# A vision tower on eight cores: mix products per pair, group steps on a tighter schedule, and another order of the scan's output

## Chip, cores and metric

One Trainium2 chip, all 8 cores, one launch. Each core takes 8 of the 64 images and all weights. The time is that of the slowest core in device microseconds; the launch is one program, and the weights stream in once per execution on every core.

## The reference

Three stages; x is cut into 64 patches n of 768 values (pairs of patches below), 64 images b.

```python
q = einsum('bnf,nfd->bnd', flat, Wq) + bq      # k, v likewise, weights of their own for each patch
scores = einsum('bnd,cnd->nbc', q, k) / sqrt(192)
attn = einsum('nbc,cnd->bnd', softmax(scores), v)        # over images, per patch
att = layernorm(attn) * ln_g + ln_b + flat @ p1_w + p1_b
h = ((((att @ w0 + b0) @ w1 + b1) @ w2 + b2) @ w3 + b3) @ w4 + b4
h = softmax(h + att @ p2_w + p2_b, axis=2)
h = concat([cls_tok, h], axis=1)                           # 65 tokens
# state-space layer, on layernorm(h): 192 channels x 16 states, scanned along the tokens
state = exp(-delta * lam) * state + delta * B;  y = state * C;  h = h + y @ Wout.T + bout
# layernorm, round to int8, @ int8 weight_t, * 0.0002, + bias; h = h + that
```

## The kernel before

The chain w0 to w4 is linear, so the kernel folds it once (`fold_all`): w3t with w4, then w2t, w1t, w0t, each with the product before it. One fold is six blocks of six products, PSUM banks in turn, each copied by ACT (`fold_copied`). Then the 64 patches go through in 32 pairs n. For a pair, PE computes k (all 64 images) and q (the core's own 8) in three parts (`kq`: two halves of k as they land, then all of q), and v in three parts (`values`, one pair later), both in float32, each float32 product as two records. `turn` turns k and q, DVE adds biases, `score` makes the scores, DVE and ACT weigh them (`weigh`), `place` turns the probabilities, which ACT copies to probT.

Weights come on SP's queue (L350 to L381) into a ring of three slots (kq halves of 1152 KB, v halves of 576 KB). For n >= 3 SP waits until PE has finished the pair whose slot it fills (L365, L371). For each n the order is x (every second n), kq(n), v(n-1), then bv where a group begins. At n = 2 SP waits for the third fold and the product weff, since the slot and wout's place hold fold matrices (L360, L362). Before the loop SP issues w4, w3t in two halves by columns, eight small loads, w2t, w1t, w0t and p1t.

Eight pairs make a group of 16 tokens x 8 images = 128 rows; a first group holds only the class token. When a group's last pair has its probabilities, `mix` multiplies them with v: first three quadrants, 12 records, then the last one. `own` adds the projection of the core's own patches; ACT copies it (L726). Then come: center (DVE L895, POOL the deviation), attn_turn, project, soften (softmax, and layer norm, resid on DVE L920), token_turn, step_size (step, B and C; C stays in PSUM, bank ps_mix, B is copied to b_rep by ACT L747), split (delta in three bf16 parts), stack (ACT L757 and DVE L941 bring the parts to partitions for the replication), and seven batches of 2, 4, 4, 4, 4, 4, 2 tiles of 128 channel-states: spread (PE replicates delta with bf16 products), scan_input (DVE L961), decay (ACT L767, exponentials), scan (DVE L969), read_states (DVE L979, times C, written in (t b) order), output (PE, L606, y with Wout into ps_o, after an identity product with resid that opens the bank). Last quantise, quant_turn, ffn, finish, and the store on ACT's queue (L808).

The order of everything is written by hand: `schedule()` makes one list, ORDER, and each engine walks the list and does its own part of each step. `group_hooks` cuts a group's steps into hooks, 29 for a full group, empty ones among them; six hooks fit into a pair (one after each part of kq and of v). The steps of batch i are spread over hooks: scan and read two later (SCAN_LAG), output two later again. After the last pair all hooks of the last group follow each other.

Of the kernel before, what the change touches and what calls it, by code (L numbers as in the profile page):

```python
# [13 lines left out]
ACT = mybir.ActivationFunctionType  # L14
# [29 lines left out]
CLASS_AT = 3  # L44
SCAN_LAG = 2
SCAN_TILES = BANK // (max(GROUP_PAIRS) * 2 * OWN)
assert sum(GROUP_PAIRS) == NPAIR and max(GROUP_PAIRS) * 2 * OWN <= 128 and not any(n % 2 for n in GROUP_PAIRS)
# [34 lines left out]
def group_hooks(g):  # L82
# [15 lines left out]
def schedule():  # L98
# [3 lines left out]
    for n in range(NPAIR + 1):  # L102
        if n == CLASS_AT:
            waiting += group_hooks(GROUPS[0])
        for part in range(3):
            if n < NPAIR:
                order.append(("kq", part, n))
# [4 lines left out]
            if part == 2 and n - 1 in ends:  # L112
                order.append(("mix", 0, ends[n - 1]))
            if part == 2 and n < NPAIR:
                order.append(("copy_kq", 0, n))
                if n + 1 in ends:
                    order.append(("copy_own", 0, ends[n + 1]))
            if waiting and n < NPAIR:
                order += waiting.pop(0)
        for part in range(3):  # L120
            if n:
                order.append(("v", part, n - 1))
            if part == 0 and n < NPAIR:
# [3 lines left out]
            if part == 1 and n < NPAIR:  # L127
                order.append(("score", 0, n))
            if part == 2 and n - 1 in ends:
                order.append(("mix", 1, ends[n - 1]))  # L130
                if n < NPAIR:
                    waiting += group_hooks(ends[n - 1])
            if waiting and n < NPAIR:
                order += waiting.pop(0)
    for hook in waiting + group_hooks(GROUPS[-1]):
        order += hook
# [19 lines left out]
def vit_tower(nc, a, out):  # L156
    with ExitStack() as ctx:
# [31 lines left out]
        identb = sb("identb", [128, 128], BF16)  # L189

# [31 lines left out]
        b_rep = sb("b_rep", [128, MMAX])  # L222
# [54 lines left out]
        C_AT = BANK - D  # L277
# [7 lines left out]
        w3_loaded = [sem(f"w3_loaded{i}") for i in range(2)]  # L285
# [30 lines left out]
        on_grid = sem("on_grid")  # L316
# [857 lines left out]
```

## Time and profile before

| | us |
|---|---|
| median of 3 runs | 483.36 |
| lowest, highest | 480.03, 483.62 |
| profiled execution, own time | 481.98 |
| its span, slowest core (5) | 480.1 |
| spans of the eight cores | 476.7 to 480.1 |

Busy shares on core 5: PE 82%, weight loads 61%, DVE 30%, ACT 22%, POOL 5%. The kernel reads 138.12 MB. The span runs from a core's first instruction to its last; the own time lies 1.9 us above it. "Idle before" in a row is the time in which the engine stood still ahead of the instruction, with what released it. All float32 products of PE carry two records each. L386 and L490 are the helpers of all products and of `turn`; such rows are told apart by their tiles.

### The profile page before, as it was taken

Reading aid. Unit: us, or ns where it says so; the run is one execution under the profiler, and the core shown is the slowest. Engines: PE = TensorE matmul, PEld = TensorE weight load, DVE = VectorE, ACT = ScalarE, POOL = GpSimd, SP = SyncE. Lnnn points to the kernel's source line nnn. Section 1 sums busy time; section 2 is a strip of 40 time slices with the busy share of each in tenths; the row PEclk is TensorE's granted clock in tenths of the full one; section 3 lists DMA queues with packets and bytes.
Section 4 is the critical chain, followed back from the end, with each engine's and each line's share of the span. In section 5 each row is a group of like instructions: output and inputs, shape, how many; then the busy total and the mean of one; then the engine's idle time right before and its main releaser. Section 6 shows DMA issues by size and latency. Waiting matters only on the chain.

```text
span 480.1 us, 10924 instructions; the slowest of 8 cores (476.7 to 480.1 us)
## 1 busy us (share of the span) xinstructions
PE 391.5 (82%) x4520; PEld 293.1 (61%) x4520; DVE 142.2 (30%) x383; ACT 104.9 (22%) x356; POOL 26.0 (5%) x94
## 2 busy tenths in 40 slices
PE   0699999798875979997759699997596999968473
PEld 0699977575644656865546477775454777745462
DVE  3000011132200318920102159311012594102395
ACT  1011111143110126311101164111011540201450
POOL 0000010000100010000000200000002000000100
PEclk9899999799987989998969789999697899969578
DMA  6999999999999999999999999999999999970000
GB/s 196 264 317 335 316 328 324 331 335 321 331 336 330 331 333 331 336 329 319 336 329 331 334 334 324 341 330 317 339 342 331 325 336 321 333 240 4 1 1 8
DMA packets 25030, 139.22 MB, mean 290 GB/s; under 512 B 2883, under 2 KB 5718, under 8 KB 16406
## 3 DMA queue, kind: packets, MB, share of 16 engines
q1 hardware_dynamic: 24390, 138.13, 87.6%
q8 instruction: 37, 0.61, 0.5%
q10 hardware_dynamic: 592, 0.40, 0.3%
q14 instruction: 11, 0.09, 0.1%
HBM read 138.12 MB, written 0.40 MB: 288 GB/s over the span
## 4 chain that ended last, share of the span: by engine, by line
PE 38%; DMA 29%; SPq 22%; DVE 4%; ACT 3%; issue 3%; POOL 1%; POOLq 0%; ACTq 0%; DVEq 0%
DMA ring<-in_wkq 27%; PE ps_w L386 13%; PE ps_kq L386 10%; SPq L368 8%; PE ps_o L386 7%; SPq L374 6%; PE ps_v L386 5%; SPq L357 4%; SPq L380 3%; DMA bffn_bc<-in_bffn 3%; ACT d_stack L757 2%; PE ps_att L386 1%; DVE work L979 1%; DVE work L969 1%; SPq L345 1%
## 5 line engine op out<-in xcount | busy, mean ns | idle before, releaser
L386 PE MATMUL ps_kq<-ring,xring 128*8 128x96 f32 (+1 forms) x2304 | 132.7, 307 | 49.4 <-DMA ring<-in_wkq 49.1
L386 PEld LDWEIGHTS ps_kq<-ring,xring 128*8 128x8 f32 (+1 forms) x2304 | 96.8, 117 | 72.5 <-issue 65.0
L386 PE MATMUL ps_v<-ring,xring 128*64 128x192 f32 x768 | 84.9, 344 | 0.0
L873 DVE TENSOR_TENSOR kT_sb<-ps_att,p 96x256 f32<-96x256 f32 x32 | 13.4, 420 | 179.9 <-PE ps_att L490 179.9
L386 PEld LDWEIGHTS ps_v<-ring,xring 128*64 128x64 f32 x768 | 47.5, 139 | 20.8 <-issue 13.3
L386 PE MATMUL ps_o<-wout,work 128*128 128x192 f32 (+1 forms) x240 | 42.2, 340 | 3.5 <-DVE work L979 3.5
L767 ACT ACTIVATE work<-ps_w,neglam 128x128 f32<-128x128 f32 (+1 forms) x120 | 32.5, 349 | 30.0 <-DVE work L961 29.9
L386 PEld LDWEIGHTS ps_o<-wout,work 128*128 128x128 f32 (+1 forms) x240 | 32.4, 173 | 7.4 <-DVE work L979 4.8
L969 DVE TENSOR_TENSOR_SCAN work<-work 128x544 f32<-128x544 f32 (+3 forms) x35 | 32.9, 939 | 0.0
L719 ACT ACTIVATE probT<-ps_att 128x16 f32<-128x16 f32 x32 | 5.9, 186 | 116.9 <-PE ps_att L386 116.9
L386 PE MATMUL ps_w<-ring 128*128 128x192 f32 x72 | 15.3, 382 | 15.9 <-DMA ring<-in_w3t 11.6
L979 DVE TENSOR_TENSOR work<-work,ps_mix 128x512 f32<-128x512 f32 (+3 forms) x35 | 27.7, 791 | 0.3
L708 ACT ACTIVATE prob<-ps_att,smax 40x64 f32<-40x64 f32 x32 | 9.9, 309 | 75.0 <-DVE smax L884 74.7
L386 PEld LDWEIGHTS ps_w<-ring 128*128 128x128 f32 x72 | 14.7, 232 | 16.1 <-issue 16.1
L697 ACT ACTIVATE kq_sb<-ps_kq 128x288 f32<-128x288 f32 x32 | 13.2, 413 | 42.3 <-PE ps_kq L386 42.3
L961 DVE TENSOR_TENSOR work<-ps_w,b_rep 128x512 f32<-128x512 f32 (+3 forms) x35 | 18.0, 515 | 11.0 <-PE ps_w L386 10.6
L1077 POOL COPY xown<-xring 128x96 f32<-128x96 f32 x32 | 8.3, 289 | 216.7 <-DMA xring<-in_x 151.1
L386 PE MATMUL ps_w<-d_stack,stack_spread 96*128 96x128 bf16 (+1 forms) x120 | 12.6, 226 | 6.8 <-ACT d_stack L757 5.8
L490 PE MATMUL ps_att<-ident,kq_sb 128*96 128x128 f32 x96 | 17.2, 289 | 0.5 <-ACT kq_sb L697 0.5
L386 PEld LDWEIGHTS ps_w<-d_stack,stack_spread 96*128 96x128 bf16 x120 | 7.9, 105 | 12.1 <-issue 11.4
L490 PEld LDWEIGHTS ps_att<-ident,kq_sb 128*96 128x96 f32 x96 | 9.1, 128 | 9.8 <-issue 6.0
L386 PEld LDWEIGHTS ps_att<-pick,prob 40*64 40x64 f32 x128 | 7.0, 149 | 12.5 <-issue 9.9
(145 smaller groups left out, 326.7 us busy)
## 6 DMA issues: line engine op xcount, KB each, us to landing
ring<-in_wkq SPq DMA_DIRECT2D x64, 1152.0 KB, 27.5
ring<-in_wv SPq DMA_DIRECT2D x64, 576.0 KB, 27.7
xring<-in_x SPq DMA_DIRECT2D x16, 768.0 KB, 28.4
ring<-in_w3t SPq DMA_DIRECT2D x2, 1152.0 KB, 11.8
work<-in_w2t SPq DMA_DIRECT2D x1, 2304.0 KB, 18.1
wout<-in_w1t SPq DMA_DIRECT2D x1, 2304.0 KB, 24.1
wout<-in_wout SPq DMA_DIRECT2D x1, 2304.0 KB, 14.4
ring<-in_w SPq DMA_DIRECT2D x1, 576.0 KB, 4.8
```

The source lines that it names most:

```text
L357: sp.dma_start(xring[:, slot:slot + 2, :, :, :].rearrange("p n k e c -> p (n k e c)"), a["x"][i]).then_inc(x_loaded[i % XRING], 16)
L368: sp.dma_start(ring[:, at:at + PIECE], a["wkq"][n, i]).then_inc(kq_loaded[n % RING][i], 16)
L374: sp.dma_start(ring[:, at + i * PIECE // 2:at + (i + 1) * PIECE // 2], a["wv"][n - 1, i]).then_inc(v_loaded[(n - 1) % RING][i], 16)
L380: sp.dma_start(bv_ring[0:g.M, g.g % 2, :], a["bv"][OWN * (g.t0 - 1):OWN * (g.t0 - 1) + g.M, :]).then_inc(bv_loaded[g.g % 2], 16)
L386: return nc.tensor.matmul(o, l, r, start=start, stop=stop, skip_group_check=True)
L490: last = nc.tensor.transpose(ps_att[0:DH, i * 128:(i + 1) * 128], kq_sb[:, i * DH:(i + 1) * DH], ident[:, :])
L697: fn(kq_sb[:, :], ps_kq[:, 0:D + DH], ACT.Copy).wait_op(kq_done, n + 1, "sem-ge").then_inc(kq_copied, 1)
L767: last = fn(segments(a_buf, g, j, j + 1)[:, :, 1:], ps_w[i % 3][:, (j - j0) * g.M:(j - j0 + 1) * g.M].rearrange("p (b t) -> p b t", t=g.T) ...
L873: v.tensor_tensor(kT_sb[:, :, :, :].rearrange("p h e c -> p (h e) c"), ps_att[0:DH, 0:256].rearrange("p (i c) -> p i c", c=NB), bk[:, n, : ...
L961: v.tensor_tensor(in_tiles(segments(db_buf, g, j0, j1)[:, :, 1:]), rep, b, ALU.mult).wait_op(rep_ps, g.b0 + i + 1, "sem-ge").then_inc(inpu ...
L969: v.tensor_tensor_scan(h_buf[:, j0 * w:j1 * w], a_buf[:, j0 * w:j1 * w], db_buf[:, j0 * w:j1 * w], 0.0, ALU.mult, ALU.add).wait_op(decay_r ...
L979: v.tensor_tensor(y_buf[:, j0 * g.M:j1 * g.M].rearrange("p (j t b) -> p j b t", t=g.T, b=OWN), in_tiles(segments(h_buf, g, j0, j1)[:, :, 1 ...
```

## The change

- **Start.** The small loads go to ACT's queue, ahead of its table load. w3t comes in three pieces of two chunks j (6144 contiguous bytes a row; before 1536). The first fold (`first_fold`) loops over chunks j outside and the six output blocks inside, two blocks per bank. ACT's three operations on lam stand behind the first fold's copies.
- **SP's order.** kq(2) is issued after the first fold (fold_ps 6); then v(1), the wait for the third fold, wout, the wait for weff, v(2). At the end v(30) is issued ahead of kq(31).
- **Last pairs.** v(30) is computed before kq(31); the q products of kq(31) are split over both halves; v(31) in parts of 3, 1 and 2 chunks around turn and score.
- **Mix per pair.** Each pair's mix product (two records) comes by itself, two pairs behind; the product with crow that opens OWN_COLS moves from `own` to the group's first mix. copy_own comes one part earlier.
- **Tighter hooks.** 23 in place of 29 per full group: fewer empty ones, and output one hook behind the read (OUTPUT_LAG = 1). The class group's hooks begin at pair 4, not 3.
- **Order of the scan's output.** y is written in (b t) order, ps_o's rows too; resid enters through by_row, a permutation made once by DVE, in the place of the identity; the store's DRAM side is rearranged. C is copied to SBUF with B in one copy (bc_rep). The replication is as before: three bf16 parts.
- **POOL.** carry() of a full group comes at center, not at split.

```diff
@@ group_hooks
-        hooks += [["center"]] + 2 * wait + [["attn_turn"], ["project", "soften", "step_bias"]] + 2 * wait
+        hooks += [["center"]] + 0 * wait + [["attn_turn"], ["project", "soften", "step_bias"]] + 1 * wait
-    hooks += [["token_turn"], ["step_size", "split"]] + wait + [["stack"]]
-    for i in range(g.nb + SCAN_LAG + 2):
-        step = [("spread", i), ("scan", i - SCAN_LAG), ("decay", i), ("read", i - SCAN_LAG), ("output", i - SCAN_LAG - 2)]
+    hooks += [["token_turn"], ["step_size", "split"]] + 0 * wait + [["stack"]]
+    for i in range(g.nb + SCAN_LAG + OUTPUT_LAG):
+        step = [("spread", i), ("scan", i - SCAN_LAG), ("decay", i), ("read", i - SCAN_LAG),
+                ("output", i - SCAN_LAG - OUTPUT_LAG)]
-    hooks += [["quantise"]] + 3 * wait + [["quant_turn"], ["ffn", "finish"], ["store"]]
+    hooks += [["quantise"]] + 2 * wait + [["quant_turn"], ["ffn", "finish"], ["store"]]
@@ schedule, the last pair (final = 31)
+    for part in range(3):
+        order.append(("v", part, final - 1))
+        if part == 1:
+            order.append(("place", 0, final - 1))
+            order.append(("mix", 0, final - 2))
+        hook()
+    order.append(("copy_v", 0, final - 1))
+    order.append(("kq", 0, final))
+    hook()
+    order.append(("mix", 0, final - 1))
+    order.append(("kq", 1, final))
+    order.append(("copy_kq", 0, final))
+    order.append(("v", 0, final))
+    order.append(("turn", 0, final))
+    order.append(("v", 1, final))
+    order.append(("score", 0, final))
+    order.append(("v", 2, final))
+    order.append(("copy_v", 0, final))
+    order.append(("place", 0, final))
+    order.append(("mix", 0, final))
@@ SP
-            for i in range(2):
-                cols = slice(i * KT // 2 * 128, (i + 1) * KT // 2 * 128)
-                sp.dma_start(w3t[:, :, cols], a["w3t"][:, :, cols]).then_inc(w3_loaded[i], 16)
-            for dst, src in small:
-                sp.dma_start(dst, src).then_inc(small_loaded, 16)
+            for i in range(3):
+                chunks = slice(2 * i, 2 * i + 2)
+                sp.dma_start(w3t[:, chunks, :], a["w3t"][:, chunks, :]).then_inc(w3_loaded[i], 16)
...
+                if n == NPAIR - 1:
+                    load_values(n - 1)
+                if n < NPAIR:
+                    if n == RING - 1:
+                        sp.wait_ge(fold_ps, KT)
+                    elif n >= RING:
+                        sp.wait_ge(kq_done, n - RING + 1)
...
+                if n not in (0, RING, NPAIR - 1):
+                    load_values(n - 1)
                 if n == RING - 1:
                     sp.wait_ge(fold_ps, 3 * KT)
                     sp.dma_start(wout[:, :, :], a["wout"]).then_inc(wout_loaded, 16)
                     sp.wait_ge(weff_ps, 1)
+                    load_values(n)
@@ PE
+            def first_fold():
+                for j in range(KT):
+                    if j % 2 == 0:
+                        pe.wait_ge(w3_loaded[j // 2], 16)
+                    for i in range(KT):
+                        last = mm(ps_w[i // 2][:, i % 2 * D:(i % 2 + 1) * D], w3t[:, j, i * 128:(i + 1) * 128], w4[:, j, :],
+                                  j == 0 and i % 2 == 0, j == KT - 1)
...
+            def mix(n):
+                g = GROUP_OF[n]
+                q, side = divmod(n - g.p0, 2)
+                if n == g.p0:
...
+                    mm(ps_mix[0:g.M, OWN_COLS], quads[:, 0:g.M], crow[:, :], True, False)
...
+                pe.wait_ge(placed, n + 1)
+                last = mm(ps_mix[QUAD * q:QUAD * (q + 1), 0:D + 1], probT[:, 2 * q + side, :], v_sb[:, 2 * q + side, :], False,
+                          side == 1).wait_op(v_copied, n + 1, "sem-ge")
...
-                    mm(ps_o[0:g.M, 0:D], ident[0:g.M, 0:g.M], resid[0:g.M, :], True, False)
+                    mm(ps_o[0:g.M, 0:D], by_row[:, :], resid[0:g.M, :], True, False)
@@ ACT
+            for dst, src in small:
+                act.dma_start(dst, src).then_inc(small_loaded, 16)
-                fn(b_rep[:, 0:g.M], ps_w[2][:, 0:g.M], ACT.Copy).wait_op(bc_ps, 2 * g.g + 1, "sem-ge").then_inc(bc_ready, 1)
+                fn(bc_rep[:, cols], ps_w[2][:, cols], ACT.Copy).wait_op(bc_ps, g.g + 1, "sem-ge").then_inc(bc_ready, 1)
-                    act.dma_start(out[OWN * n.t0:OWN * n.t0 + n.M, :], o_sb[0:n.M, :]).then_inc(stored, 16)
+                    act.dma_start(out[OWN * n.t0:OWN * n.t0 + n.M, :].rearrange("(t b) d -> b t d", b=OWN),
+                                  o_sb[0:n.M, :]).then_inc(stored, 16)
@@ DVE
-                v.tensor_tensor(y_buf[:, j0 * g.M:j1 * g.M].rearrange("p (j t b) -> p j b t", t=g.T, b=OWN),
+                v.tensor_tensor(y_buf[:, j0 * g.M:j1 * g.M].rearrange("p (j b t) -> p j b t", t=g.T, b=OWN),
```

## Rows read from the trace of the kernel before

**Rows 1.** First line of the page.

```profile
span 480.1 us, 10924 instructions; the slowest of 8 cores (476.7 to 480.1 us)
```

**Rows 2.** The page's DMA digits, slices of 12 us, and one DMA issue.

```profile
DMA  6999999999999999999999999999999999970000
...
ring<-in_w3t SPq DMA_DIRECT2D x2, 1152.0 KB, 11.8
```

**Rows 3.** Stretches: PE, PEld, DVE, ACT, POOL busy; then clock, DMA share, GB/s.

```profile
6.00:14.00 8.00, 2.36 (x7) 2.39 (x8) 0.34 (x1) 0.00 (x0) 0.00 (x0) 1.00 0.85 250
14.00:18.00 4.00, 3.22 (x18) 2.92 (x17) 0.00 (x0) 0.00 (x0) 0.00 (x0) 1.00 0.97 166
18.00:56.00 38.00, 34.56 (x215) 33.18 (x216) 1.12 (x5) 6.08 (x20) 0.00 (x0) 0.96 1.00 324
...
68.00:422.00 354.00, 303.12 (x3937) 218.58 (x3933) 109.16 (x305) 80.33 (x281) 20.83 (x72) 0.91 1.00 330
...
428.00:434.00 6.00, 5.95 (x72) 4.13 (x72) 0.00 (x0) 0.59 (x2) 0.00 (x0) 0.50 0.25 104
434.00:441.00 7.00, 6.79 (x73) 4.17 (x71) 1.02 (x5) 1.16 (x4) 0.00 (x0) 0.97 0.01 2
441.00:461.00 20.00, 11.47 (x56) 9.14 (x56) 11.17 (x27) 9.11 (x29) 2.76 (x8) 0.59 0.00 0
```

**Rows 4.** Waits of SP's queue: us in total, times, longest.

```profile
SPq L365 <- PE ps_kq L386: 73.8, 18, 8.6
...
SPq L360 <- PE ps_w L386: 21.9, 1, 21.9
```

**Rows 5.** DMA issues from 377 to 383 us: median us to landing.

```profile
ring<-in_wkq SPq DMA_DIRECT2D x2, 1152.0 KB, 23.4
```

**Rows 6.** One group of PE's records by form, whole span: busy us, mean ns.

```profile
L386 PE MATMUL ps_o<-wout,work 128*128 128x192 f32 x192 | 38.6, 343 | 3.5 <-DVE work L979 3.5
```

**Rows 7.** SP's last issues, kq31, then v30 and v31: ns, starts, latency.

```profile
L368 SPq DMA_DIRECT2D ring<-in_wkq x2: 328/540/752, 401.6 to 402.0; - x2
DMA to landing us min/median/max: 22.7/24.3/25.9
...
L374 SPq DMA_DIRECT2D ring<-in_wv x4: 327/381/729, 405.6 to 413.4; - x4
...
DMA to landing us min/median/max: 19.1/21.9/24.8
```

**Rows 8.** Timeline of the last pairs: start, us, instruction.

```profile
428.05 2.19 PE L386 MATMUL ps_kq<-ring,xring 128*64 128x192 f32 x12 [1.42 <-DMA ring<-in_wkq]
...
434.01 0.70 PE L490 MATMUL ps_att<-ident,kq_sb 128*96 128x128 f32 x3
...
435.45 0.40 PE L386 MATMUL ps_att<-kT_sb,qT_sb 96*8 96x64 f32 x8
...
437.02 0.19 ACT L719 ACTIVATE probT<-ps_att 128x16 f32<-128x16 f32 x1
...
440.86 0.42 DVE L895 SCALAR_TENSOR_TENSOR attn<-bv_ring,ps_mix 128x192 f32<-128x192 f32 x1 [4.57 <-PE ps_mix L386]
```

**Rows 9.** Groups of DVE's instructions by form, whole span: busy us, mean ns.

```profile
L979 DVE TENSOR_TENSOR work<-work,ps_mix 128x512 f32<-128x512 f32 x20 | 21.5, 1077 | 0.1
L961 DVE TENSOR_TENSOR work<-ps_w,b_rep 128x512 f32<-128x512 f32 x20 | 13.5, 674 | 2.5 <-PE ps_w L386 2.1
```

**Rows 10.** Timeline of the last group's scan loop, and the store.

```profile
459.06 1.49 PE L386 MATMUL ps_o<-wout,work 128*128 128x192 f32 x4
...
460.34 0.63 PE L386 MATMUL ps_w<-d_stack,stack_spread 96*128 96x128 bf16 x4
...
460.96 1.26 DVE L969 TENSOR_TENSOR_SCAN work<-work 128x544 f32<-128x544 f32 x1
...
463.63 1.26 DVE L969 TENSOR_TENSOR_SCAN work<-work 128x544 f32<-128x544 f32 x1
...
478.18 0.34 ACTq L808 DMA_DIRECT2D tower_out<-o_sb  x1
```

More of the change, by code:

```diff
@@ L43 @@
 GROUP_PAIRS = (8, 8, 8, 8)
-CLASS_AT = 3
+CLASS_AT = 4
 SCAN_LAG = 2
+OUTPUT_LAG = 1
 SCAN_TILES = BANK // (max(GROUP_PAIRS) * 2 * OWN)
-assert sum(GROUP_PAIRS) == NPAIR and max(GROUP_PAIRS) * 2 * OWN <= 128 and not any(n % 2 for n in GROUP_PAIRS)
+assert set(GROUP_PAIRS) == {8} and sum(GROUP_PAIRS) == NPAIR and max(GROUP_PAIRS) * 2 * OWN <= 128 and not any(n % 2 for n in GROUP_PAIRS)
 class Group:
@@ L101, in schedule, with hook @@
     ends = {g.last: g for g in GROUPS if g.np}
-    for n in range(NPAIR + 1):
+    final = NPAIR - 1
+    def hook():
+        if waiting:
+            order.extend(waiting.pop(0))
+    for n in range(final):
         if n == CLASS_AT:
@@ L111, in schedule @@
                 order.append(("place", 0, n - 1))
-            if part == 2 and n - 1 in ends:
-                order.append(("mix", 0, ends[n - 1]))
-            if part == 2 and n < NPAIR:
+            if part == 1 and n + 1 in ends:
+                order.append(("copy_own", 0, ends[n + 1]))
+            if part == 2:
                 order.append(("copy_kq", 0, n))
[L116 to L119, printed above, removed]
+                if n > 1 and n - 2 not in ends:
+                    order.append(("mix", 0, n - 2))
+            hook()
         for part in range(3):
@@ L126, in schedule @@
                 order.append(("copy_v", 0, n - 1))
-            if part == 1 and n < NPAIR:
+            if part == 1:
                 order.append(("score", 0, n))
             if part == 2 and n - 1 in ends:
[L130 to L136, printed above, removed]
+                order.append(("mix", 0, n - 1))
+                waiting += group_hooks(ends[n - 1])
+            hook()
+    last = ends[final]
+    for part in range(3):
+        order.append(("v", part, final - 1))
+        if part == 1:
+            order.append(("place", 0, final - 1))
+            order.append(("mix", 0, final - 2))
+        hook()
+    order.append(("copy_v", 0, final - 1))
+    order.append(("kq", 0, final))
+    hook()
+    order.append(("mix", 0, final - 1))
[9 more added lines that the diff above has]
+    order.append(("mix", 0, final))
+    for steps in waiting + group_hooks(last):
+        order += steps
     return order
@@ L454, in kq @@
                         pe.wait_ge(kq_copied, n)
+                chunks = range(part * KT // 2, (part + 1) * KT // 2) if n == NPAIR - 1 else range(KT) if part == 2 else ()
                 if part < 2:
@@ L460, in kq @@
                                k == 0, k == KT - 1)
-                else:
-                    for k in range(KT):
+                if chunks:
+                    for k in chunks:
                         x = xring[:, n % (2 * XRING), k, :, :]
```

117 lines of the change are left out of this document (54 added, 63 removed).

## The prediction

> **What bounds the kernel now.** I read the spans of the eight cores first: 476.7 to 480.1 us [rows 1], so the cores do the same thing, and core 5, the slowest, stands for them. Then the page's second part and its queue lines [rows 2], under the page's busy shares. PE is busy 82%, which looks like the bound, but the line to see is the one under it: the DMA engines are at nine tenths from the second slice to the 36th, and move about 330 GB/s. The table by stretches [rows 3] says it sharply: from 68 to 422 us DMA share 1.00 at 330 GB/s. So the kernel is a stream of weights with work hidden under it, and three places are left in which time can be won: the start of the stream, the work between its last bytes and the centring of the last group (440.86), and the 39 us behind that in which DMA is at 0. In the middle only a queue that runs dry would cost anything. How far is it from dry? SP's waits for slots [rows 4] (L365, 73.8 us) look alarming, but SP runs ahead: the transfers issued in the worst burst, after group work had held PE up, landed 23.4 us after issue [rows 5]. That lead is the cover of the whole middle.
>
> The profiled execution took 481.98 us for a span of 480.1, so 1.9 us lie around it. I sum against 481.98; the median of the three runs shown is 483.36, 1.4 us more, and I add that at the end.
>
> **The start.** w3t came in 1536-byte pieces (three of six column blocks of each row) and now comes in thirds of two whole chunks, 6144 bytes a piece, the size of x's. The eight small loads go from SP's queue to ACT's. From 6 to 14 us the engines moved 250 GB/s, from 14 to 18 us 166, later 324 to 330 [rows 3]. Lost: 8 x (330-250)/330 = 1.9 us, and 4 x (330-166)/330 = 2.0 us. The first stretch is w3t's: issued ahead of the small loads, it landed 11.8 us later in the median [rows 2]; the second is that of the small loads behind it. I give back 1.6 of the 1.9 us, nothing of the 2.0, since the small bytes and pieces are the same. Bounds: 0 (another cause of the slow start) and 3.9.
> The Trainium skill (DMA: Bandwidth & Descriptors, "Issuing engines are not separate DMA queues") says that loads begun by several engines run on the same 16 DMA engines and that this saves issue time only. No row of before shows loads from two queues at the start. By that rule the second stretch keeps its 2.0 us.
>
> PE's fold begins its second matrix earlier: SP also issues kq(2) already after the first fold (fold_ps 6), no longer after the third. Both are worth nothing to the stream: SP's longest wait there, 21.9 us at L360 [rows 4], passed while the share stood at 1.00 (18 to 56 us [rows 3]). A dry queue there had been the price, and there was none. ACT's three lam operations move behind the first six copies, off that path.
>
> **The middle.** Hooks per group go from 29 to 23, six of them per pair: 4.8 pairs become 3.8. A group's 48 output records are 9.7 us of PE (38.6 over four [rows 6]); own, mix, projection, step and replication products are about as much again, so I take 20 us with the gaps, as an estimate. Per pair that is 20/3.8 - 20/4.8 = 1.1 us more, over 3.8 pairs 4 us more backlog. The lead shrinks from 23.4 to about 19 us, so 0. The mix products are the same 16 records per group, spread over pairs; carry() moves ahead of the centring on POOL, busy 5% of the span; the class group starts a pair later; bv's loads stay where they were. All 0: the stream hides them. Without that cover the 4 us would show in each of three bursts.
>
> **The last pairs.** Before, kq31's halves landed at 401.6 + 22.7 = 424.3 and 402.0 + 25.9 = 427.9, v30 by 406.0 + 24.8 = 430.8, v31 at 413.4 + 19.1 = 432.5 or little later [rows 7]. Behind 428.05 PE did half of kq31, its 48 q records, all of v30, turn, score, v31 (24 records, 2.17 us), and the last four mix records: 12.8 us until DVE's L895 at 440.86 [rows 8]. Now SP sends v30 ahead of kq31; each has the place of the bytes that landed there, so v30 lands by 424.3, kq31 by 427.9 and 430.8, v31 by some 433. Behind 430.8 (PE ends the first half of kq31, q products included, at 428.05+3.2 = 431.2): half of kq31 at the low clock 2.2 + 1.05 = 3.2 us, to 434.4. There the clock is up (0.50, then 0.97 [rows 3]). v31's first 12 records take 1.2, from the start of the turn to the score's 1.4 (434.01 to 435.45), from the score to the last probT copy and the mix 2.0 (435.45 to 437.2, and the hand-over), the mix 0.6: 439.6, less 0.3 for a turn at the high clock: I take 439.3, a gain of 1.5 us. Bounds: with the high clock throughout 438.0 (gain 2.8); with the low one throughout 441.6 (loss 0.7). The queue is deep enough for the new order: v30's own wait (v27 done) is the one it had at 405.6, and kq31 behind it goes out 4 us later than at 401.6, still more than 20 us ahead.
>
> **The scan loop of the last group.** read_states (L979) wrote y with a step of eight floats; now y is (b t) as the states are, C comes from SBUF, and a permutation matrix in the place of the identity puts resid into that order at the same cost (same two records). For the price I have two rows of one shape [rows 9]: L979 with 512 elements 1077 ns, L961, also a product of two tensors, one of them in PSUM, with contiguous runs, 674 ns. I take 0.67 us. In the loop of the last group [rows 10] DVE is the bound: scan, input, read, 2.67 us a step (460.96 to 463.63). A read of 512 is on it five times (0.4 shorter, of which I count 0.34 from start to start, since the engine overlaps a start with the end before it): four steps x 0.34 + 0.4 for the last, + 0.1 for the first, short one = 1.9 us. The last short read hides under output(5) on PE, whose 12 records (2.23 us) stand at the end as before, so OUTPUT_LAG of one saves nothing itself. Bounds: 0 (the step isn't the cause) and 2.1. PE's share per step at the high clock, about half of 3.6 us (below), stays under 2.33.
> Costs: bc_rep is one copy of 256 columns that waits for both products, 0.1 us. The last store now has [8][16] rows on the DRAM side. Before, 1.6 us lay between its issue (478.18 + 0.34 [rows 10]) and the end of the span. Between 0 and as much again; most of that is latency, and 96 KB at 330 GB/s are 0.3 us, so I take 0.2.
> The Trainium skill (DMA: Bandwidth & Descriptors, "Why a DMA increments its semaphore by 16 and not by 1") says that a DMA runs on the largest number of engines, at most 16, that divides the slowest dimension of both sides: 128 gave 16, 8 would give 8. It speaks against this edit; no row of before shows a store of that form. By it the moving part would double, +0.3 in place of +0.2.
>
> **Sum.** 1.6 + 1.5 + 1.9 - 0.1 - 0.2 = 4.7 us. 481.98 - 4.7 = 477.3, and with the 1.4 us to the median 478.7 (-0.96%).
>
> **Rivals.** (a) The start gives nothing back, as the time of the small loads moves into w3t's. For: the same pieces on the same engines. Against: the small loads stood behind w3t in one queue. 480.3. Much the same, 480.6, if the read keeps its 1.08 us since C or the states set it: that would be "the change doesn't do what it says". Against that: L961.
> (b) More is won: the small loads hide beside w3t (2.0 more), and PE holds the high clock in the last pairs (1.3 more): 475.4. For: the low clock of 428 to 434 came in the wait for kq31, and v30's products now stand in that wait. Against: v30 lands by 424.3, and 3.7 us of waiting are left.
> (c) The low clock in the scan loop. From 441 to 461 PE was granted 0.59, and at the low clock four output records took 1.49 us and four replication ones 0.63 [rows 10], so a step of eight and four is 3.6 us. Now output(0) stands ahead of spread(4) in PE's order, so DVE would wait for PE. It decides if the clock isn't up by output(1), some 461 us. Four steps of 3.6 against 2.67: +3.7 in place of -1.9, 484.3. Against: with PE no less busy the clock came up at this very point before.
> (d) Slower: the queue runs dry. If the packed hooks held PE back by more than the 23.4 us of lead, each further us would be lost in all of three bursts. All of a group's 20 us at once, on top of 8.6 that SP waited for a slot at most [rows 4], would be 28.6, 5.2 us past the lead: 3 x 5.2 - 4.7 = +10.9, 494.3. Against: the hooks can't be packed into less than 3.8 pairs, each of 2304 + 1152 + 384 KB, which the stream brings in 11.9 us.
>
> **Chances.** The forecast 0.58, with its own range 477.0 to 480.5; (a) both forms 0.18; (b) 0.15; (c) 0.05; (d) 0.04. The range of 8 in 10 takes (a) and (b) in: 475.0 to 482.4. One per cent, about what a measurement of this kernel can tell from no change, is at 478.5: just under half of the forecast's chance and all of (b)'s lie below it, faster 0.44; slower is (d), 0.04, and a little for a (c) that costs twice as much: 0.05; the rest 0.51.
>
> **What the profile would show.** Start: 6 to 14 us above 300 GB/s. Middle: share 1.00 to 420 us; below 0.95 anywhere means (d). End of the stream: the last ring transfer some 1.6 us earlier, L895's counterpart 3 us earlier. Scan: the read of 512 elements at 0.67 us and steps of 2.33; a step of 3 us or more means (c). The prediction is wrong if the time falls by over 8 us (a stream that got faster in its middle), or not at all.

## The result, and the profile after

The changed kernel takes 474.99 us (median of 4 runs, 474.71 to 476.41), the kernel before, run beside it, 481.72 us (4 runs, 480.03 to 483.62): ratio 0.9863, 95% interval 0.9836 to 0.989, so 6.7 us less. Its profiled execution took 476.41 us for a span of 474.9; before, 481.98 for 480.1. The two executions differ by 5.2 us of span, and this is what can be accounted for. In some executions the cores of one die run over 1% longer at a lower granted clock; those are left out of all ratios here, but not out of the medians.

The page of the changed kernel: first line, clock, DMA digits and GB/s of the 40 slices, and w3t's issue.

```profile
span 474.9 us, 10965 instructions; the slowest of 8 cores (469.9 to 474.9 us)
...
PEclk9989999899997998999778899999789899999558
DMA  7999999999999999999999999999999999980000
GB/s 196 271 326 329 321 336 330 325 332 332 332 330 330 337 326 338 329 332 334 333 325 332 338 328 340 330 332 331 327 332 331 345 335 333 329 285 25 1 1 8
...
ring<-in_w3t SPq DMA_DIRECT2D x3, 768.0 KB, 12.6
```

The slowest core is now core 0. The DMA digits are those of [rows 2] but for the first and the 36th, 7 and 8 for 6 and 7: a little more at the start, and a stream that fills the same slices. The stretches, columns as in [rows 3]:

```profile
6.00:14.00 8.00, 1.87 (x6) 1.91 (x7) 0.49 (x2) 0.29 (x1) 0.00 (x0) 1.00 1.01 283
14.00:18.00 4.00, 4.00 (x17) 4.00 (x16) 0.00 (x0) 0.00 (x0) 0.00 (x0) 1.00 0.95 179
18.00:56.00 38.00, 35.20 (x220) 33.77 (x219) 1.12 (x5) 5.96 (x20) 0.00 (x0) 0.96 1.00 323
...
68.00:422.00 354.00, 305.05 (x3947) 218.35 (x3943) 103.84 (x305) 82.43 (x282) 21.03 (x73) 0.94 1.00 332
...
428.00:434.00 6.00, 5.36 (x91) 3.66 (x87) 0.19 (x1) 0.41 (x1) 0.00 (x0) 1.00 0.10 37
434.00:441.00 7.00, 4.17 (x36) 2.29 (x32) 2.84 (x11) 1.92 (x7) 1.00 (x4) 0.96 0.00 0
441.00:461.00 20.00, 13.85 (x59) 11.78 (x60) 13.23 (x26) 10.04 (x31) 0.86 (x3) 0.50 0.01 1
```

Against [rows 3]: the first two stretches moved 283 and 179 GB/s for 250 and 166; the middle is the same; and from 428 to 434 us the granted clock is 1.00 where it was 0.50. The middle had its lead, too. SP's queue waited for slots about as it had [rows 4], longest 8.7 us, and the wait for folds fell from 21.9 to 8.9 us:

```profile
SPq L398 <- PE ps_kq L419: 74.9, 21, 8.7
SPq L369 <- PE ps_v L419: 69.5, 18, 7.3
...
SPq L405 <- PE ps_w L419: 8.9, 1, 8.9
```

The timeline of the last pairs, to the centring of the last group (the counterpart of [rows 8]):

```profile
427.61 1.81 PE L419 MATMUL ps_kq<-ring,xring 128*64 128x192 f32 x36 [0.58 <-DMA ring<-in_wkq]
...
430.38 1.81 PE L419 MATMUL ps_kq<-ring,xring 128*64 128x192 f32 x36 [0.64 <-DMA ring<-in_wkq]
...
432.12 1.20 PE L419 MATMUL ps_v<-ring,xring 128*64 128x192 f32 x12
...
434.38 0.40 PE L419 MATMUL ps_att<-kT_sb,qT_sb 96*8 96x64 f32 x8
...
436.81 0.42 DVE L944 SCALAR_TENSOR_TENSOR attn<-bv_ring,ps_mix 128x192 f32<-128x192 f32 x1 [1.59 <-PE ps_mix L419]
```

A half of kq31 with its 24 q records now takes 1.81 us; before, 12 records alone took 2.19 [rows 8]. The centring (L944) is at 436.8, 4.0 us earlier. The last group's scan loop and the store, for [rows 10]:

```profile
453.94 1.28 DVE L1018 TENSOR_TENSOR_SCAN work<-work 128x544 f32<-128x544 f32 x1
...
456.32 1.28 DVE L1018 TENSOR_TENSOR_SCAN work<-work 128x544 f32<-128x544 f32 x1
456.45 2.42 PEld L419 LDWEIGHTS ps_o<-wout,work 128*128 128x128 f32 x8 [0.57 <-DVE work L1026]
456.45 2.93 PE L419 MATMUL ps_o<-wout,work 128*128 128x192 f32 x8 [0.31 <-DVE work L1026]
...
458.70 1.28 DVE L1018 TENSOR_TENSOR_SCAN work<-work 128x544 f32<-128x544 f32 x1
...
472.18 0.62 ACTq L854 DMA_DIRECT2D tower_out<-o_sb  x1
```

And DVE's groups, for [rows 9]:

```profile
L1026 DVE TENSOR_TENSOR work<-work,bc_rep 128x512 f32<-128x512 f32 x20 | 13.7, 683 | 0.1
L1010 DVE TENSOR_TENSOR work<-ps_w,bc_rep 128x512 f32<-128x512 f32 x20 | 13.5, 674 | 10.1 <-PE ps_w L419 10.1
```

A scan starts every 2.38 us (453.94, 456.32, 458.70); it was 2.67.

Cut into stages, each by its first or last event on the slowest core. The second pair of columns is another chip (core 3 of each kernel; its runs are told in experiment 5). Of the changed kernel its core 1 was as slow, 468.3 us: last landing at 425.3, 4.6 us to the centring, 16.0 to the first scan.

| stage, us | before (core 5) | after (core 0) | before, 2nd chip | after, 2nd chip |
|---|---|---|---|---|
| start to last landing in the ring | 433.6 | 433.0 | 427.2 | 426.3 |
| last landing to centring | 7.3 | 3.8 | 6.9 | 3.8 |
| centring to the group's first scan | 15.7 | 15.6 | 15.7 | 15.6 |
| first scan to quantise's statistics | 16.8 | 15.1 | 16.8 | 15.1 |
| statistics to the store's issue | 4.8 | 4.7 | 4.5 | 4.7 |
| store's issue to the end | 1.9 | 2.7 | 1.9 | 2.8 |
| span | 480.1 | 474.9 | 473.0 | 468.3 |

### The profile page after: what moved, and what is told of

It reads as the page before. It is cut to its first block, busy times and chain, and to the rows that moved or that the text cites. A ratio compares the mean times of both kernels' runs of the same rounds, so it can differ in the third digit from the quotient of the medians.

```text
span 474.9 us, 10965 instructions; the slowest of 8 cores (469.9 to 474.9 us)
## 1 busy us (share of the span) xinstructions
PE 392.0 (83%) x4520; PEld 292.8 (62%) x4520; DVE 135.2 (28%) x384; ACT 106.8 (22%) x356; POOL 25.4 (5%) x94
## 2 busy tenths in 40 slices
DMA packets 23862, 139.22 MB, mean 293 GB/s; under 512 B 2867, under 2 KB 4166, under 8 KB 15238
## 4 chain that ended last, share of the span: by engine, by line
DMA 39%; PE 38%; SPq 7%; DVE 7%; issue 3%; ACT 3%; POOL 2%; ACTq 1%; POOLq 0%; DVEq 0%
DMA ring<-in_wkq 33%; PE ps_w L419 13%; PE ps_kq L419 9%; PE ps_o L419 7%; DMA bffn_bc<-in_bffn 5%; PE ps_v L419 5%; SPq L401 3%; SPq L413 2%; DVE work L1018 2%; ACT d_stack L803 2%; PE ps_mix L419 2%; SPq L372 2%; PE ps_att L419 1%; DVE work L1026 1%; PE ps_att L533 1%
## 5 line engine op out<-in xcount | busy, mean ns | idle before, releaser
L419 PE MATMUL ps_kq<-ring,xring 128*8 128x96 f32 (+1 forms) x2304 | 124.3, 298 | 35.5 <-DMA ring<-in_wkq 35.2
L419 PEld LDWEIGHTS ps_kq<-ring,xring 128*8 128x8 f32 (+1 forms) x2304 | 93.4, 114 | 54.7 <-issue 47.8
L419 PE MATMUL ps_o<-wout,work 128*128 128x192 f32 (+1 forms) x240 | 44.1, 348 | 1.9 <-DVE work L1026 1.7
L419 PEld LDWEIGHTS ps_o<-wout,work 128*128 128x128 f32 (+1 forms) x240 | 34.0, 179 | 5.8 <-DVE work L1026 4.3
L1010 DVE TENSOR_TENSOR work<-ps_w,bc_rep 128x512 f32<-128x512 f32 (+3 forms) x35 | 18.0, 515 | 23.0 <-PE ps_w L419 23.0
L419 PE MATMUL ps_mix<-v_sb,probT 128*32 128x193 f32 x64 | 17.3, 354 | 1.7 <-ACT v_sb L749 1.3
L1026 DVE TENSOR_TENSOR work<-work,bc_rep 128x512 f32<-128x512 f32 (+3 forms) x35 | 18.3, 523 | 0.3
L419 PE MATMUL ps_att<-kT_sb,qT_sb 96*8 96x64 f32 x256 | 13.0, 220 | 2.3 <-issue 1.6
## 6 DMA issues: line engine op xcount, KB each, us to landing
ring<-in_w3t SPq DMA_DIRECT2D x3, 768.0 KB, 12.6
```

Source lines behind the costliest of these rows:

```text
L419: return nc.tensor.matmul(o, l, r, start=start, stop=stop, skip_group_check=True)
L1010: v.tensor_tensor(in_tiles(segments(db_buf, g, j0, j1)[:, :, 1:]), rep, b, ALU.mult).wait_op(rep_ps, g.b0 + i + 1, "sem-ge").then_inc(inpu ...
L1026: v.tensor_tensor(y_buf[:, j0 * g.M:j1 * g.M].rearrange("p (j b t) -> p j b t", t=g.T, b=OWN), in_tiles(segments(h_buf, g, j0, j1)[:, :, 1 ...
```

## The experiments

The experiments are three sets of four kernels (1 to 4, 5 to 7, 8 to 10), each set on a chip of its own with runs of the kernel before beside them; medians are compared within a set only. The second set's chip is the "2nd chip" of the tables. The kernel before had 476.41 us in the first set, 475.68 in the second, 479.05 in the third. The first set has no run of the changed kernel unaltered; experiment 3 stands in for it. Each diff is against the changed kernel unless it says otherwise.

**1. The last pairs as before** (e1), to see how much of the gain is theirs.

```diff
-    for n in range(final):
+    for n in range(NPAIR):
...
-                if n == NPAIR - 1:
-                    load_values(n - 1)
...
-                for k in ((0, 1, 2), (3,), (4, 5))[part] if n == NPAIR - 1 else (2 * part, 2 * part + 1):
+                for k in (2 * part, 2 * part + 1):
```

> The changed kernel with the last two pairs as before the change (kq31 issued ahead of v30, v30 computed behind kq31, the q products of kq31 in one part, v31 in three equal parts). Theory A (the new order takes v30's products out of the path and keeps TensorE's clock at its high level): the low clock comes back at about 425 us, and from the last weights' landing to the centring of the last group it takes 6 to 7 us where the changed kernel takes 3.8; the time is 2.5 to 3.5 us above the changed kernel's, so about 478 us. Theory B (the gain came from the stream's end, not from the order): landing to centring stays near 4 us and the time within 1 us of 475.

Measured: 472.91 us (6 runs), 0.9914 [0.9882, 0.9945] of before, and 1.8 us above experiment 3 (471.13, [0.9799, 0.9924]), whose stages are those of the changed kernel. The two intervals overlap, so it is the traces that decide. Last landing to centring took 5.7 to 7.3 us on the eight cores, as before. Two stretches around the last landing (425.7) on its slowest core, core 1:

```profile
417.00:423.00 6.00, 3.35 (x35) 2.25 (x34) 0.00 (x0) 0.18 (x1) 0.00 (x0) 0.70 0.70 253
423.00:429.00 6.00, 5.99 (x81) 3.86 (x73) 0.88 (x4) 0.72 (x2) 0.00 (x0) 0.73 0.08 30
```

And core 1 of the changed kernel on the second chip (last landing at 425.3):

```profile
417.00:423.00 6.00, 5.37 (x82) 3.86 (x75) 0.36 (x2) 1.16 (x4) 0.00 (x0) 1.00 0.51 201
423.00:429.00 6.00, 5.81 (x89) 3.50 (x77) 0.88 (x4) 1.02 (x3) 0.00 (x0) 1.00 0.03 10
```

Before the bytes end, the old order leaves PE 3.35 us of work in six on this core, the new one 5.37, and the clock fell in the first and not in the second. That pair is a wide one: from 8.7 to 2.7 us ahead of the last landing PE was busy 2.8 to 4.1 us on this run's cores, 2.9 to 5.0 in the kernel before, 2.6 to 5.4 in the changed one, so the busy time doesn't separate the two orders. Over the 18 us around the last landing (14 before it, 4 after) the time at the low clock was 3.4 to 6.8 us on each of this run's eight cores, and 0.0 on 79 of the 80 cores of the ten profiles with the new order (the other had 0.04 us). The kernel before varies from core to core. On its five cores without any in its two profiles the landing stood 4.4 to 4.5 us from the centring; on the eleven others, with 3.4 to 10.2 us of low clock, 5.2 to 7.3. With the new order it was 3.6 to 3.8 us on 71 cores and 4.1 to 4.7 on nine. So on most cores the order itself is worth 4.5 - 3.8 = 0.7 us, and the clock that it keeps up the rest, 7.3 - 4.5 = 2.8 us on the slowest core.

What PE did before the clock fell comes nearer to a reason, without showing it. From 14 us ahead of the last landing to 1 us behind it, PE's longest pause was 1.9 to 3.2 us on the 19 cores (this run and before's two profiles) on which the clock fell, begun ahead of the fall on 18 of them; it was 1.6 to 1.7 on four of the five others, and with the new order 0.6 to 1.9. But 2.4 us once did no harm in either order.

**2. Plain store rows** (e2): the device stores ps_o's rows as they lie and the host puts them in order. What it leaves out is the (b t) to (t b) rearrangement on the chip.

```diff
-                    act.dma_start(out[OWN * n.t0:OWN * n.t0 + n.M, :].rearrange("(t b) d -> b t d", b=OWN),
-                                  o_sb[0:n.M, :]).then_inc(stored, 16)
+                    act.dma_start(out[OWN * n.t0:OWN * n.t0 + n.M, :], o_sb[0:n.M, :]).then_inc(stored, 16)
```

> The changed kernel with the last edit of the store undone: each group's rows go out in the order in which they stand in the tile, 128 plain rows, and the host lays them out. Theory A (the rearranged side of the store put it on half the DMA engines and made its issue longer): issue 0.34 us in place of 0.62, from the issue's start to the span's end 1.9 us in place of 2.7, time 0.8 us below the changed kernel's. Theory B (the 2.7 us are chance of one execution): 2.7 us again and no change.

Measured: 469.99 us (4 runs), 0.9852 [0.9809, 0.9895]. From the store's issue to the end of each span it took 1.9 to 2.0 us, against 2.7 to 2.9 in every profile with the rearranged store. On core 4, whose span is 468.4:

```profile
466.48 0.34 ACTq L854 DMA_DIRECT2D tower_out<-o_sb  x1
```

The issue is 0.28 us shorter (0.34 for 0.62), the flight behind it 0.5 us: 468.4 - 466.48 - 0.34 = 1.6 for 474.9 - 472.18 - 0.62 = 2.1. The rearranged store costs 0.8 us.

**3. The old hooks** (e3): CLASS_AT 3, OUTPUT_LAG 2, and the empty hooks of before, 29 for a group.

```diff
-CLASS_AT = 4
+CLASS_AT = 3
...
-OUTPUT_LAG = 1
+OUTPUT_LAG = 2
...
-        hooks += [["center"]] + 0 * wait + [["attn_turn"], ["project", "soften", "step_bias"]] + 1 * wait
+        hooks += [["center"]] + 2 * wait + [["attn_turn"], ["project", "soften", "step_bias"]] + 2 * wait
...
```

> The changed kernel with the hooks as before the change: 29 for a full group, output two hooks behind the read, the class group from pair 3. Theory A (the spacing is hidden under the stream): from 100 to 400 us the engines move the same 332 to 333 GB/s, the scan loop of the last group takes the same 15.1 us, the time is within 1 us of the changed kernel's. Theory B (closer steps let the stream run faster in its middle, 330 to 332 GB/s, by freeing ring slots earlier): 330 to 331 GB/s comes back and the time is 1 to 2 us higher.

Measured: 471.13 us (4 runs), 0.9862 [0.9799, 0.9924]. First scan to statistics 15.1 us on every core, and 336 GB/s from 100 to 400 us, as in the changed kernel. By the traces the tighter hooks did nothing, either way; the interval alone, 3 us to each side, could not say so.

**4. The old start** (e4): the small loads on SP's queue and w3t in two halves by columns.

```diff
-            for i in range(3):
-                chunks = slice(2 * i, 2 * i + 2)
-                sp.dma_start(w3t[:, chunks, :], a["w3t"][:, chunks, :]).then_inc(w3_loaded[i], 16)
+            for i in range(2):
+                cols = slice(i * KT // 2 * 128, (i + 1) * KT // 2 * 128)
+                sp.dma_start(w3t[:, :, cols], a["w3t"][:, :, cols]).then_inc(w3_loaded[i], 16)
+            for dst, src in small:
+                sp.dma_start(dst, src).then_inc(small_loaded, 16)
...
```

> The changed kernel with the loads of the start as before the change: the eight small loads on SP's queue behind w3t, w3t in two halves by columns with pieces of 1536 bytes; the first fold still runs over chunks outside, and waits for both halves. Theory A (the start is worth what the table by stretches shows, 0.16 MB by 18 us on the slowest core, up to 1 MB by 40 us on others): the stream's end 0.5 to 2 us later, the time 0.5 to 2 us higher. Theory B (the start gives nothing, the stream's end is set elsewhere): the time within 0.5 us.

Measured: 471.51 us (4 runs), 0.9889 [0.984, 0.9938], 0.4 us above experiment 3: a difference inside the noise. The bytes say it more finely. Megabytes moved in each stretch, mean over the eight cores, worked out from each core's GB/s:

| us | before, 2nd chip | e4, old start | changed, 2nd chip | e7, distinct rows |
|---|---|---|---|---|
| 0 to 14 | 3.11 | 3.10 | 3.18 | 3.23 |
| 14 to 18 | 0.78 | 0.75 | 1.02 | 1.38 |
| 18 to 56 | 12.36 | 12.46 | 12.17 | 12.58 |
| 56 to 80 | 7.86 | 8.06 | 8.16 | 8.16 |
| sum | 24.11 | 24.37 | 24.53 | 25.35 |

The middle of the stream ran at 336 GB/s on both chips, so the two can be set side by side. At 330 GB/s the old start costs (24.53 - 24.37)/0.33 = 0.5 us. That is no more than executions differ: experiments 1 to 3, with the new start on this run's own chip, had 24.54, 24.42 and 24.74 MB. The other part of what the changed kernel has gained by 80 us, (24.37 - 24.11)/0.33 = 0.8 us, is still there with the old start, and (8.06 - 7.86)/0.33 = 0.6 us of it lies between 56 and 80 us.

**5. The changed kernel again, and the kernel before** (c_after, c_before), as the controls of the second set.

> The changed kernel itself, again, as the measure for the runs of this call. The ratio to the kernel before should lie at 0.986 once more (0.984 to 0.989). By the term for the stream's middle: if the step from 331 to 333 GB/s between 100 and 400 us belongs to the change, this run stands 1 GB/s or more above the kernel before on the same chip; if it belongs to the executions, both show the same.

> The kernel before itself, for a profile on the same chip as the changed one. Theory A (the stream's middle is the same in both): the same GB/s from 100 to 400 us as the changed kernel here, and the same megabytes by 40 us to within what the start's edits give (0.1 to 1 MB). Theory B (the change made the middle faster): 1 GB/s or more below it.

Measured: 470.32 us (6 runs), 0.9888 [0.9864, 0.9912]; the kernel before, profiled, 474.93 us. The middle ran at the same 336 GB/s in both. The new order of SP shows here. Core 1 of before, then of the changed kernel:

```profile
56.00:80.00 24.00, 22.81 (x288) 17.80 (x282) 3.78 (x12) 4.16 (x13) 1.22 (x6) 1.00 0.99 320
```

```profile
56.00:80.00 24.00, 22.81 (x287) 17.76 (x288) 3.77 (x12) 4.27 (x13) 0.89 (x4) 1.00 1.00 339
```

The share is 0.99 against 1.00, the rate 320 against 339; over the eight cores the mean rate is 327 against 340, and on the chip of the first result 324 against 333. Before, SP's last issues on this core while it waited for the folds were v at 31.8 and x at 33.4 us, and then none came until wout at 55.9 and kq(2) at 60.7; now kq(2) goes out at 33.2 and 36.2 and v(1) by 43.0. That this edit is the cause is argued from the place, not shown: no run undid it alone (experiment 10 has two more rows on it). The second thing to see is in the same profile, cores 1 and 0:

```profile
14.00:18.00 4.00, 4.00 (x23) 4.00 (x22) 0.00 (x0) 0.00 (x0) 0.00 (x0) 1.00 0.92 201
```

```profile
14.00:18.00 4.00, 4.00 (x20) 4.00 (x20) 0.00 (x0) 0.00 (x0) 0.00 (x0) 1.00 1.10 364
```

One core was spared the slow stretch and ended its stream at 421.7, the other at 425.3. Something at the start costs each core a different amount, and the slowest sets the time.

**6. The old writing order of read_states** (e6): y in (t b) order, the identity for resid, the plain store; C stays in SBUF. The host puts the rows in order, as in experiment 2.

```diff
-                v.tensor_tensor(y_buf[:, j0 * g.M:j1 * g.M].rearrange("p (j b t) -> p j b t", t=g.T, b=OWN),
+                v.tensor_tensor(y_buf[:, j0 * g.M:j1 * g.M].rearrange("p (j t b) -> p j b t", t=g.T, b=OWN),
...
```

> The changed kernel with y written as before the change, in (t b) order with a step of eight floats; so the identity takes resid in and the store has plain rows. C still comes from SBUF. Theory A (the step of the write is what made the read 1.08 us): the product of 512 elements takes 1.07 us again, the last group's scan loop 1.7 us more (16.8 in place of 15.1), and as the store gives 0.8 us back the time is about 0.9 us above the changed kernel's. Theory B (C in PSUM was the cause): the product stays at 0.68 us and the time falls by 0.8 us.

Measured: 471.76 us (8 runs), 0.9902 [0.9878, 0.9926], 1.4 us above the control although its store is the cheap one; the intervals overlap, and the rows say it more surely. The read:

```profile
L1025 DVE TENSOR_TENSOR work<-work,bc_rep 128x512 f32<-128x512 f32 x20 | 21.7, 1084 | 0.1
```

1084 ns with C in SBUF, 1077 with C in PSUM [rows 9], 683 with y contiguous. The step of 32 bytes on the written side is the whole cause; where C lies is nothing. First scan to statistics: 16.8 us, as before. The Trainium skill (SBUF — State Buffer, "Door 1: The DMA port swizzle", its note on "cachelines") says that lines are 16 bytes long and that each access which goes to a new line pays; a step of 32 bytes does so at every element, and these rows agree: 2.1 ns an element for 1.3.

**7. The two bias vectors as 128 rows** (e7). `bout` and `bffn` are one row of 768 bytes each, which 128 descriptors read again and again; here they come from memory as 128 equal rows, with as many packets (23862) and bytes. The host lays the rows out.

```diff
-            (bout_bc[:, :], a["bout"].partition_broadcast(128)), (bffn_bc[:, :], a["bffn"].partition_broadcast(128))]
+            (bout_bc[:, :], a["bout"]), (bffn_bc[:, :], a["bffn"])]
...
```

> The changed kernel with bout and bffn laid out by the host as 128 rows each, so that the two small loads of 96 KB read 128 different rows of memory in place of one row 128 times. Theory A (the one row is what holds the DMA engines at 179 GB/s from 14 to 18 us): that stretch runs above 250 GB/s, 1 to 2 us of stream are won and the time falls by 1 to 2 us. Theory B (small pieces as such are the price): below 220 GB/s again and no change within 0.5 us.

Measured: 467.98 us (4 runs), 0.9833 [0.9806, 0.9861] of before, 2.3 us under the control, and no run of either among those of the other (467.05 to 468.76 against 469.71 to 471.86). The slow stretch is gone on all eight cores, 337 to 362 GB/s. Core 3, the slowest:

```profile
14.00:18.00 4.00, 4.00 (x21) 4.00 (x20) 0.00 (x0) 0.00 (x0) 0.00 (x0) 1.00 1.01 349
```

The streams ended at 421.3 to 424.5 us, all but one of the control's at 424.9 to 426.3. By the table above the gain up to 80 us is (25.35 - 24.53)/0.33 = 2.5 us. Reading one row over and over is what slowed the stretch.

**8. The small loads alone back on SP's queue** (e5), w3t in chunks as in the changed kernel. With it, in the third set, the changed kernel once more (c2).

```diff
+            for dst, src in small:
+                sp.dma_start(dst, src).then_inc(small_loaded, 16)
...
-            for dst, src in small:
-                act.dma_start(dst, src).then_inc(small_loaded, 16)
```

> The changed kernel, unaltered, as the control of this call. By both theories 0.986 to 0.989 of the kernel before; store to end of span 2.7 to 2.8 us; last ring landing to centring 3.7 to 4.6 us.

> The changed kernel with the small loads back on SP's queue, behind w3t in whole chunks. Theory (the one-row loads cost their time wherever they stand; the queue is no gain): same time as the control within 0.5 us, the slow stretch moves from 6 to 18 us to 14 to 20 us, first fold done some us earlier but kq0 unchanged. Rival (the ACT queue gave the start's gain): 1.5 to 2 us slower than the control. Second rival (the ACT queue harms): 1 us faster or more.

Measured: the control 470.83 us (6 runs), 0.9826 [0.9797, 0.9855]; with the small loads on SP 471.44 us (6 runs), 0.9838 [0.981, 0.9866]. The two can't be told apart. What the queue does change is when PE gets its small inputs. The bias row behind the first fold, in the changed kernel of the first profile:

```profile
12.13 14.44 PE L419 MATMUL ps_w<-ring 128*128 128x192 f32 x72 [12.13 <-DMA ring<-in_w3t]
...
29.36 0.82 PE L419 MATMUL ps_o<-ring,p 128*1 128x192 f32 x12 [2.79 <-DMA bffn_bc<-in_bffn]
```

and with the loads on SP:

```profile
23.02 0.82 PE L421 MATMUL ps_o<-ring,p 128*1 128x192 f32 x12
```

On ACT's queue the last small load came at 29.2 us, and PE stood 2.8 us for it; on SP's it came at 20.0. Neither moved kq0 (67.7 and 66.6 us on the two slowest cores), and neither moved the time.

**9. Both additions together** (e8): the changed kernel with the plain store of experiment 2 (the host puts the rows in order) and the rows of experiment 7, as the faster version that these point to.

> The changed kernel with both additions: the two bias vectors as 128 rows in memory, and the last stores with plain rows. Theory (independent places): 2.3 us from the loads plus 0.8 us from the store, so 3 us below the control, about 0.982 of before, 14 to 18 us at 340 GB/s or more on every core, store to end 1.9 us. Rival (the store's 0.8 us or the stream's 2 us hides behind the other): no more than 2.3 us below the control.

Measured: 469.81 us (6 runs; 469.55 without the one that took 476.60), 0.9805 [0.9769, 0.9842]. The stretch from 14 to 18 us had 344 to 373 GB/s on the eight cores (170 to 401 in the control), the store took 1.9 to 2.0 us to the end: both edits did their part. Yet the median is 1.0 to 1.3 us under the control, not 3, and the intervals overlap. By 80 us it was 25.20 MB ahead of 24.51, 2.1 us; from 80 to 400 us it moved 107.2 MB where the control moved 107.4, 0.6 us back. The rest isn't accounted for. So experiment 7's version is shown to beat both kernels on its chip (its interval ends at 0.9861, the control's begins at 0.9864); that the two edits add up is not shown.

**10. The rows in the kernel before** (e9): before.py's kernel with the edit of experiment 7 alone.

> The kernel before with one edit: the two bias vectors as 128 rows in memory. Theory (the repeated reading of one row is what slows the second stretch, before as after): about 2 us below the kernel before, 0.995 to 0.996, and 14 to 18 us at over 300 GB/s where it had 166 to 180. Rival (only with the loads on ACT's queue beside w3t do they cost): ratio 1.000 and the stretch still at 170 to 200.

Measured: 478.12 us (12 runs), 0.998 [0.9957, 1.0003]: no answer. The stretch from 14 to 18 us had 232 to 311 GB/s (157 to 296 in the second set's profile of before), so the theory's half of it came. But the slowest cores were held back by something else. Core 0:

```profile
30.00:45.00 15.00, 15.00 (x85) 14.15 (x84) 0.00 (x0) 1.98 (x6) 0.00 (x0) 0.81 1.02 310
...
56.00:68.00 12.00, 12.00 (x77) 9.32 (x76) 1.47 (x3) 0.66 (x2) 0.00 (x0) 0.81 0.69 224
```

PE was granted 0.81, which is neither of the two levels that the other rows show (0.50 and 1.00), from 24 to 103 us without a break; the folds took longer, and the DMA share fell to 0.69 while SP waited for them (24.5 us at L360, for 21.9 in [rows 4]). kq0 started at 72.7 us; on core 3, which kept 1.00 there, at 66.0. Cores 1, 4 and 5 had the 0.81 too, cores 2, 3, 6 and 7 never; these four had moved 24.65 MB by 80 us, where the kernel before had 24.11 on the second chip, which would be 1.6 us. Whether the 0.81 is what hid the gain stays open: before's own runs on this chip had slowed cores too.

The same clock stood in experiment 1's profile, on its cores 0 and 1 from 33 us on, and there SP had the new order. Core 0:

```profile
56.00:68.00 12.00, 12.00 (x77) 9.21 (x76) 1.47 (x3) 1.34 (x5) 0.00 (x0) 0.81 1.01 344
```

PE did the same work at the same clock, and the stream ran at 344 GB/s (338 on core 1) where here it ran at 219 to 255 on the four cores. The new order of SP covers a late fold. The chips differ and other edits lie between the two kernels, so this supports experiment 5's reading and does not prove it.

## Why the prediction was right in most places and wrong in its sizes

478.7 us was forecast; 474.99 came, just under the low end, 475.0. The signs of the terms for start, last pairs, scan loop and store were right; the sizes of all but the scan loop's were not, and one edit costed at nothing seems to have been worth something. Besides, the forecast stood on the median shown, 483.36; the kernel before had 481.72 over all four runs, and that is 1.6 of the 3.7 us. The change was forecast at 4.7 us; 5.2 were measured in the profiled spans and 6.7 in the medians.

- **The start, 1.6 forecast.** Up to the last landing the slowest core gained 0.6 us, on the second chip 0.9; the mean core 433.32 - 430.17 = 3.15 and 426.95 - 424.95 = 2.0. Of the 3.15, (106.32 - 105.88)/0.332 = 1.3 us came between 80 and 400 us, at 331 and 332 GB/s; the second chip, with 336 in both, doesn't repeat that. As forecast the first stretch got faster, but to 283 GB/s and not above 300, and w3t still took 12.6 us to land. The step that failed is the cause: pieces of 6144 bytes were to give back what those of 1536 lost. By experiment 4 the whole edit of the start is worth 0.5 us, inside the spread, so rival (a) was nearer; the pieces alone moved 3.20 MB by 14 us (experiment 8) for 3.10, 0.3 us. The slow thing was the two one-row loads (experiment 7), and they hit single cores hard; that the slowest core gained less than the mean fits this, but no run separates it. I kept the second stretch as it was "since the small bytes and pieces are the same"; that they read one row was in the kernel text, and I gave it no price.
- By the rule of the Trainium skill (DMA: Bandwidth & Descriptors, "Issuing engines are not separate DMA queues") the second queue saves issue time only: the trace agrees on the slowest cores, 179 GB/s for 166 in that stretch, and the time is +0.6 us, within the noise, with the loads back on SP. Over the eight cores the stretch moved more (1.02 MB for 0.78) and the one behind it less (12.17 for 12.36): part of the price only moved.
- **SP's order, nothing forecast.** "A dry queue there had been the price, and there was none" looked at the share alone, and only up to 56 us. From 56 to 80 us on core 1 of the second chip the share was 0.99 and the rate 320 GB/s; 339 came after. By the mean over the cores 0.6 to 0.9 us, on the path; its cause is argued only.
- **The middle, nothing forecast:** right. The share stayed, and the shortest time to landing of a half of kq between 100 and 400 us was 20.6 us for 21.8; experiment 3's traces put the hooks at zero. Rival (d) had nothing to show for it.
- **The last pairs, 1.5 forecast.** Mis-sized: last landing to centring fell by 3.5 us on the slowest core (3.1 on the second chip's core 3, 2.2 against its core 1), and 1.8 us of median hang on this edit by experiment 1, with overlapping intervals. The landings came as forecast (the halves of kq31 at 427.6 and 430.4). The term took the clock to be low until kq31 was done; it never fell. That was the bound "with the high clock throughout" (2.8) and the second half of rival (b), argued against since "3.7 us of waiting are left". v30's products cut the waits to 1.3 us at most on the slowest core.
- **The scan loop, 1.9 forecast:** 1.7 came. The read was 683 ns (0.67 taken), the step 2.38 us (2.33). Rival (c) saw the right thing and priced it wrongly: the clock stayed at 0.50 until 460.9 us, eight output records took 2.93 us, more than a step. But output runs behind the scans and the next replication needed only its place in PE's order by the following step; DVE stayed the bound.
- **bc copy and the rest, -0.1 forecast:** with centring to scan and statistics to store it came out at +0.2. The latter is chance: in every profile of either kernel the cores have 4.5 to 4.8 us there, and on the second chip it went the other way.
- **The store, -0.2 forecast.** Mis-sized: -0.8. The Trainium skill's rule (DMA: Bandwidth & Descriptors, "Why a DMA increments its semaphore by 16 and not by 1") spoke against the edit and would have made it -0.3; its direction agrees with experiment 2, but longer issue (0.28 us) and longer flight (0.5) together are more than a moving part of 0.3 us doubled.

Together on the slowest cores: 0.6 + 3.5 + 1.7 + 0.2 - 0.8 = 5.2 us, the difference of the spans. Between this and the medians' 6.7, and between the ratios of the three chips with the kernels unaltered (0.9863, 0.9888, 0.9826), nothing is settled but one hint: where the ratio was lowest the kernel before had cores with a mean clock under 0.88 in 11 of the 14 runs compared, the changed kernel in none of 6. The changed order isn't immune, as one run each of experiments 1 and 3 had such cores.

## What to carry to other kernels

Near the end of a stream order the work so that what has landed fills the waits for what hasn't: on the slowest core the products saved 0.7 us by themselves, the clock that stayed up 2.8. When the DMA share reads near 1.00, read the GB/s beside it: 166 (share 0.97) and 320 (0.99) stood where over 330 was to be had, and both were time. Write scanned results in the order in which they lie, and price what then has to be undone elsewhere, down to the last store, which has nothing to hide under.

## What the hardware showed that was not expected

- Two loads of 96 KB that each read one 768-byte row 128 times, on all eight cores at once, held the engines at 157 to 296 GB/s for 4 us (before, second chip) where 128 distinct rows of the same size gave 337 to 362; some 2 us of the stream, with cores hit very unequally (201 and 364 GB/s in one execution).
- A store whose memory side is [8][16] rows took 0.62 us to issue for 0.34, and 0.5 us longer to land.
- A float32 result written in steps of 32 bytes cost DVE 1084 ns for 512 elements, 621 for 256; contiguous 683 and 420.
- A granted clock of 0.81, neither of the two usual levels, for 79 us without a break on core 0 of experiment 10 (cores 1, 4 and 5 alike, the other four never) and for 137 us on core 0 of experiment 1. With before's order of issues the stream starved under it (224 GB/s), with the new order it didn't (344).
